# Shared experts moved into the routing in fp32, with thirteen weight pairs, four row pairs and the attention weights fetched there

**Profile.** How to read it: one execution, slowest core, us unless ns; L and a number is a source line. 1 busy time by engine, 2 the same in 40 slices (tenths; PEclk the granted TensorE clock), 3 DMA queues, 4 the chain that set the end, 5 groups by cost and what they waited for, 6 DMA issues and landing times. The chain is left out here.

```text
span 823.7 us, 18051 instructions
## 1 busy us (share of the span) xinstructions
PE 708.3 (86%) x5606; PEld 628.1 (76%) x5607; DVE 650.8 (79%) x1299; ACT 452.3 (55%) x1183; POOL 471.8 (57%) x418
## 2 busy tenths in 40 slices
PE   1701369999999999579999999999999999999993
PEld 1600159999999999468888888888888888888873
DVE  5199958666666666378889899889898898998995
ACT  1502133444444444277777677677776776776760
POOL 1100074555555551177777777776777776777760
PEclk9855579999999999899999999999999999999998
DMA  6200077999999998112112121221221221222211
GB/s 230 83 0 0 3 216 226 294 288 295 288 297 292 289 292 255 45 46 60 56 54 72 57 81 53 70 70 55 61 70 58 64 70 64 62 68 56 77 52 64
DMA packets 60355, 99.52 MB, mean 121 GB/s; under 512 B 10240, under 2 KB 35584, under 8 KB 60192
## 3 DMA queue, kind: packets, MB, share of 16 engines
q1 hardware_dynamic: 39856, 56.51, 22.3%
q0 software_dynamic: 9216, 25.18, 11.1%
q10 hardware_dynamic: 11248, 17.41, 5.6%
HBM read 77.96 MB, written 21.10 MB: 120 GB/s over the span
## 5 line engine op out<-in xcount | busy, mean ns | idle before, releaser
L761 POOL DMA_INDIRECT x_in<-xn_rows,token_of x128 | 123.3, 963 | 166.6 <-POOLq L240 76.1
L1383 POOL TENSOR_TENSOR pair_lo<-pair_f,pair_hi 128x512 fp32r<-128x512 f32 x64 | 89.9, 1404 | 68.2 <-ACT pair_hi L1235 68.2
L1326 DVE TENSOR_TENSOR w_lo<-w_f,w_hi 128x1024 fp32r<-128x1024 f32 x64 | 114.7, 1792 | 3.7 <-ACT w_hi L1213 3.6
L1205 ACT ACTIVATE w_f<-ps_s 128x1024 f32<-128x1024 f32 x64 | 65.7, 1027 | 88.9 <-PE ps_s L1065 88.8
L820 DVE TENSOR_TENSOR he<-ps_gu,gate_e 64x256 f32<-64x256 f32 x128 | 54.7, 427 | 67.1 <-ACT gate_e L739 66.1
L1395 POOL TENSOR_TENSOR q_scale<-q_var,minus_half 128x4 f32<-128x4 f32 x64 | 75.6, 1181 | 28.1 <-DVE q_var L1345 26.6
L1380 POOL TENSOR_TENSOR pair_f<-w_f 128x512 f32<-128x512 f32 x64 | 83.4, 1304 | 4.1 <-ACT w_f L1205 2.3
L1063 PE MATMUL ps_q<-wa_hi,xs_hi 128*128 128x256 f32 x256 | 76.9, 301 | 0.0
L1369 POOL DMA_INDIRECT sh_raw<-slot_y,slots x64 | 68.8, 1074 | 12.4 <-issue 12.4
L1333 DVE TENSOR_TENSOR ot_lo<-ot_f,ot_hi 128x512 fp32r<-128x512 f32 x64 | 74.6, 1166 | 1.4 <-ACT ot_hi L1229 1.4
L1168 PE MATMUL ps_acc<-wa_hi,ot_hi 128*128 128x256 f32 x256 | 71.4, 279 | 2.9 <-DVE ot_lo L1333 2.9
(11 more groups left out here) (221 smaller groups left out, 2189.2 us busy)
## 6 DMA issues: line engine op xcount, KB each, us to landing
we<-w_expert SPq DMA_DIRECT2D x128, 192.0 KB, 3.5
slot_y<-y_out ACTq DMA_DIRECT2D x64, 256.0 KB
rec_b<-rec_line SPq DMA_DIRECT2D x64, 256.0 KB, 3.2
wa_raw<-w_attn SPq DMA_DIRECT2D x16, 272.0 KB
x_sb<-x SPq DMA_DIRECT2D x8, 256.0 KB, 5.7
xn_rows<-x_sb SPq DMA_DIRECT2D x2, 1024.0 KB, 4.5
x_in<-xn_rows,token_of POOLq DMA_INDIRECT x128
x_back<-x SPq DMA_DIRECT2D x8, 256.0 KB, 3.7
```

Source lines behind the costliest of these rows:

```text
L761: nc.gpsimd.indirect_dma_start(x_in[:, i, k, :], None, xn_rows, bass.IndirectOffsetOnAxis(token_of[:, 2 * d + k:2 * d + k + 1], 0)).then_i ...
L1326: nc.vector.tensor_tensor(w_lo[:, i, :, :], w_f[:, :, :], w_hi[:, i, :, :].bitcast(F32), ALU.subtract).then_inc(w_lo_ready, 1)
L1383: nc.gpsimd.tensor_tensor(pair_lo[:, :], pair_f[:, :], pair_hi[:, :].bitcast(F32), ALU.subtract).then_inc(pair_lo_ready, 1)
```

**Timings so far.**

- median of 3 executions: 830.7 us (828.92 to 832.93)
- the profiled execution: time, span: 825.52 us, 823.7 us
- busy PE, DVE, ACT, POOL: 708.3, 650.8, 452.3, 471.8 us
- granted clock of PE over the span: 0.941
- moved by DMA: 99.52 MB, mean 121 GB/s
- POOL's idle time ahead of its first gather of rows: 76.1 us

**Reference program.**

```python
def _L0_ffn_ref(x, ...):        # B, T = 8, 256; D, E, F, K = 256, 64, 64, 4
    logits = (flat @ Wr.T).reshape(b, t, E) + 0.5 * dom[:, None, :]
    logits = logits.reshape(n, E)
    scores = jax.nn.softmax(logits, axis=-1)
    _, topk_idx = jax.lax.top_k(logits + router_bias, K)
    ...
    g = jnp.einsum('nd,edf->enf', flat, Wg)
    u = jnp.einsum('nd,edf->enf', flat, Wu)
    h = jax.nn.silu(g) * u
    hw = h * combine.T[:, :, None]
    out = jnp.einsum('enf,efd->nd', hw, Wd)
    for i in range(Sg.shape[0]):            # 2 shared experts, H = 256
        sh = jax.nn.silu(flat @ Sg[i]) * (flat @ Su[i])
        out = out + sh @ Sd[i]
    return out.reshape(b, t, d)

xn = _layernorm(x, axis=-1)
s = _L0_attn_ref(xn, ...)       # 16 heads of 128, one key and value head
g = _silu(_L0_ffn_ref(xn, ...))
return x + s * g
```

**Patch.** The shared experts run during the routing, in fp32 straight from the loaded weights and the transposed tokens: sixteen gate-and-up steps and eight down products for 256 tokens each, placed between the routing's own products on TensorE, with sixteen products on VectorE placed in its chain. The attention weights are loaded whole in the routing, the weights of the first 13 duos as soon as the owners are known, the rows of the first four when the token list is. The weights' ring has 13 places for 4. The layout of slots uses a ring of four tiles. The score exponentials and their sums move to the expert stage, whose loops are unrolled; the splitting of the attention weights stays there. The core of the diff:

```diff
+        RING = 13
+        WBUF = 4
+        early = ExitStack()
+        we = sbuf(early, "we", [P, RING, 2, WE])
+        x_in = sbuf(early, "x_in", [P, WBUF, 2, D])
...
+        def load_experts(sp, d):
+            _, experts_of = nc.values_load_multi_w_load_instructions(owners[0:1, 2 * d:2 * d + 2], engines=(mybir.EngineType.SP,), min_val=0, max_val=E - 1)
+            for k, e in enumerate(experts_of):
+                sp.dma_start(we[:, d % RING, k, :], w_expert[bass.ds(e, 1)].rearrange("e p n -> p (e n)")).then_inc(we_loaded[d % RING], 16)
+
+        def load_rows(d):
+            for k in range(2):
+                nc.gpsimd.indirect_dma_start(x_in[:, d % WBUF, k, :], None, xn_rows,
+                                             bass.IndirectOffsetOnAxis(token_of[:, 2 * d + k:2 * d + k + 1], 0)).then_inc(xe_loaded[d % WBUF], 16)
...
+                sp.dma_start(wa_raw[:, :], w_attn).then_inc(wa_loaded, 16)
+                sp.wait_ge(owners_kept, 1)
+                for d in range(RING):
+                    load_experts(sp, d)
...
-                act.wait_ge(less_ready, 1)
-                act.wait_ge(places_ready, 1)
-                for t in range(TILES):
-                    nc.scalar.activation(scores[:, t, :], raw_logits[:, t, :], ACT.Exp, bias=less_max[:, t:t + 1],
-                                         accum_out=score_sum[:, t:t + 1]).then_inc(scores_ready, 1)
+                act.wait_ge(xn_stored, 32)
+                for s in range(STEPS + 2):
+                    if s < STEPS:
+                        act.wait_ge(sg_done, s + 1)
+                        if s >= 2:
+                            act.wait_ge(shid_ready, s - 1)
+                        nc.scalar.activation(gate_s[:, s % 2, :].rearrange("p (h n) -> p h n", h=2), ps_sg[s % 2][:, :, :], ACT.Silu).then_inc(sgate_ready, 1)
+                    if s >= 3 and s % 2:
+                        g = (s - 3) // 2
+                        act.wait_ge(sy_done, g + 1)
+                        nc.scalar.activation(x_sb[:, g * TT:(g + 1) * TT, :], ps_sy[:, :, :], ACT.Copy).then_inc(sy_kept, 1)
...
+                pool.wait_ge(tokens_kept, 1)
+                for d in range(WBUF):
+                    load_rows(d)
...
+                def gate(s):
+                    b, half = s // 2, s % 2
+                    if s == 0:
+                        pe.wait_ge(sh_loaded, 16)
+                        pe.wait_ge(logits_copied, B)
+                    if s >= 2:
+                        pe.wait_ge(sgate_ready, s - 1)
+                    for q in range(2):
+                        for c in range(KC):
+                            at = c * SHC + (2 * half + q) * P
+                            last = nc.tensor.matmul(ps_sg[s % 2][:, q, :], sh_raw[:, at:at + P], xn_t[:, c, of_batch(b, N)], start=(c == 0), stop=(c == KC - 1))
+                    last.then_inc(sg_done, 1)
+
+                def up(s):
+                    b, half = s // 2, s % 2
+                    if s >= 1:
+                        pe.wait_ge(shid_ready, s)
+                    for q in range(2):
+                        for c in range(KC):
+                            at = (KC + c) * SHC + (2 * half + q) * P
+                            last = nc.tensor.matmul(ps_su[:, q, :], sh_raw[:, at:at + P], xn_t[:, c, of_batch(b, N)], start=(c == 0), stop=(c == KC - 1))
+                    last.then_inc(su_done, 1)
+
+                def gate_up(s):
+                    gate(s)
+                    up(s)
+
+                def down(g):
+                    pe.wait_ge(shid_ready, 2 * g + 2)
+                    if g >= 1:
+                        pe.wait_ge(sy_kept, g)
+                    for t in range(TT):
+                        for h in range(SH):
+                            at = 2 * KC * SHC + h * D
+                            last = nc.tensor.matmul(ps_sy[:, t, :], hid_t[:, g % 2, h, t * P:(t + 1) * P], sh_raw[:, at:at + D], start=(h == 0), stop=(h == SH - 1))
+                    last.then_inc(sy_done, 1)
+
+                def tokens(t):
+                    pe.wait_ge(slots_placed, t + 1)
+                    for k in range(TOPK):
+                        last = nc.tensor.matmul(ps_token[:, :], at_place[:, t % HOTS, k, :], in_block[:, t % HOTS, k, :],
+                                                start=(t == 0 and k == 0), stop=(t == TILES - 1 and k == TOPK - 1))
+                    last.then_inc(hots_used, 1)
+
+                gate(0)
                 pe.wait_ge(h1_ready, 1)
                 pe.wait_ge(tri_ready, 2)
                 for a in range(ND):
                     last = nc.tensor.matmul(ps_task[:, :, a], w2_rep[:, a, :], h1[:, :], start=True, stop=True)
                 last.then_inc(task_done, 1)
-
+                up(0)
                 pe.wait_ge(task_ready, 1)
                 nc.tensor.transpose(ps_task_t, task[:, :, :].rearrange("p b a -> p (b a)"), ident[:, :]).then_inc(task_turned, 1)
                 pe.wait_ge(task_kept, 1)
-                nc.tensor.matmul(ps_dom.rearrange("p b e -> p (b e)"), task_t[:, :], aff_sb[:, :], start=True, stop=True).then_inc(dom_done, 1)
-
-                pe.wait_ge(tri_ready, 2)
+                nc.tensor.matmul(ps_dom.rearrange("p b e -> p (b e)"), task_t[:, :], aff_sb, start=True, stop=True).then_inc(dom_done, 1)
+
+                gate_up(1)
+                gate_up(2)
+                down(0)
+                gate_up(3)
+                gate_up(4)
+                down(1)
                 pe.wait_ge(mask_ready, 2)
                 for h in range(2):
                     tiles = slice(h * TILES // 2, (h + 1) * TILES // 2)
                     nc.tensor.matmul(ps_rank[:, tiles, :], tri_b[:, :], mask_b[:, tiles, :], start=True, stop=False)
                     nc.tensor.matmul(ps_rank[:, tiles, :], ones_b[:, :], before_b[:, tiles, :], start=False, stop=True)
                 nc.tensor.matmul(ps_count, before_b[:, TILES, :], ones_b[:, :], start=True, stop=True).then_inc(ranked, 1)
-
+                gate(5)
                 pe.wait_ge(blocks_ready, 1)
                 nc.tensor.matmul(ps_starts, blocks_b[:, :], tri_b[0:E, 0:E], start=True, stop=True).then_inc(starts_done, 1)
+                up(5)
                 pe.wait_ge(owner_ready, 1)
                 nc.tensor.matmul(ps_owner, owner[:, :], ident[:, :], start=True, stop=True).then_inc(owners_done, 1)
-
-                for t in range(TILES):
-                    pe.wait_ge(slots_placed, t + 1)
-                    for k in range(TOPK):
-                        last = nc.tensor.matmul(ps_token[:, :], at_place[:, t, k, :], in_block[:, t, k, :],
-                                                start=(t == 0 and k == 0), stop=(t == TILES - 1 and k == TOPK - 1))
-                last.then_inc(tokens_done, 1)
+                gate_up(6)
+                down(2)
+                gate_up(7)
+                for pair, part_of_shared in enumerate((lambda: gate_up(8), lambda: down(3), lambda: gate_up(9), lambda: gate_up(10),
+                                                       lambda: down(4), lambda: gate_up(11), lambda: gate_up(12), lambda: None)):
+                    tokens(2 * pair)
+                    tokens(2 * pair + 1)
+                    part_of_shared()
+                down(5)
+                gate_up(13)
+                gate_up(14)
+                down(6)
+                gate_up(15)
+                down(7)
...
+                def shared_hid(s):
+                    g = s // 2
+                    dve.wait_ge(su_done, s + 1)
+                    dve.wait_ge(sgate_ready, s + 1)
+                    if g >= 2:
+                        dve.wait_ge(sy_done, g - 1)
+                    nc.vector.tensor_tensor(hid_t[:, g % 2, 2 * (s % 2):2 * (s % 2) + 2, :], ps_su[:, :, :],
+                                            gate_s[:, s % 2, :].rearrange("p (h n) -> p h n", h=2), ALU.mult).then_inc(shid_ready, 1)
                 then(nc.vector.tensor_tensor(choice[:, :, :], raw_logits[:, :, :], bcast(rbias_b[:, :].unsqueeze(1), [P, TILES, E]), ALU.add))
 
+                shared_hid(0)
...
+                    if t >= HOTS:
+                        dve.wait_ge(hots_used, t - HOTS + 1)
...
+                    if t in (3, 7, 9, 13, 15):
+                        shared_hid(8 + (3, 7, 9, 13, 15).index(t))
...
+                for s in range(13, STEPS):
+                    shared_hid(s)
...
+                for d in range(RING, DUOS):
+                    sp.wait_ge(y_done, d - RING + 1)
+                    load_experts(sp, d)
...
-                def shared_up(dst, at, done):
-                    for c in range(KC):
-                        w = slice(at + c * SHC, at + (c + 1) * SHC)
-                        nc.tensor.matmul(dst[:, :], xh[:, c, :], sh_hi[:, w], start=(c == 0), stop=False)
-                        nc.tensor.matmul(dst[:, :], xh[:, c, :], sh_lo[:, w], start=False, stop=False)
```

(249 more changed lines are left out.)

110 lines of the change are left out of this document (7 added, 103 removed).

**After the run.** New time over old: 0.9646, so faster.

The changed kernel takes 800.75 us (median of 4 runs, 797.65 to 808.23) against 831.64 us before: ratio 0.9646, 95% interval 0.9573 to 0.9718. The profiled execution took 797.65 us, span 795.9 us.

What follows compares the result with a forecast made beforehand. The prediction took VectorE's chain to bound the routing and DMA the expert stage afterwards. From 830.7 us it took 48 us off the stage and added 30 us of routing: about 812 us, 8 times in 10 between 796 and 826.

Steps and rivals of the forecast that it cites:

- That transfers at 290 to 300 GB/s would bound the stage afterwards: Expert stage: DMA bounds it after the change, 52.5 MB at 290 to 300 GB/s taking 175 to 181 us.
- 48 us off the stage: Expert stage: fewer bytes moved and the first wait for rows gone together take 48 us off.
- some 216 us of transfers: Expert stage before the change: about 63 MB moved at 290 to 300 GB/s, some 216 us.
- TensorE's own 2.2 to 2.5 us a pair: Expert stage: TensorE's own work falls to 2.2 to 2.5 us a pair, 140 to 160 us in all.
- The first wait of 8.2 us for gathered rows gone: Start of the expert stage: TensorE's 8.2 us wait for the first gathered rows disappears.
- 30 us more routing: Routing: shared products on TensorE and VectorE lengthen it by about 30 us, a few waits included.
- The tail of shared products behind the list of tokens: End of routing: six groups of products stand behind the last token product, about 22 us.
- The fp32 products: TensorE in the routing: 192 products of 256 columns, two records each, take 80 to 96 us at full clock.
- thirteen products of 0.69 us: VectorE's routing chain: thirteen of its sixteen added products, 0.69 us each; all sixteen 11 us, less 1.4 us saved.
- a few waits of no stated size: Routing: a few waits on TensorE's groups, included in the growth of about 30 us.
- The way to the slower side, TensorE at half clock through the routing: Routing: fp32 products take about 180 us, routing grows 75 us, kernel about 855 us; chance of slower 0.09.

**Why the prediction held in its time and failed in a step.**

The main cause: before, the expert stage had two holds at nearly the same pace, and the change lifts both. TensorE with the shared products woven in needs 3.5 us a pair (226.9 us over 64 pairs, from the first turn of gathered rows to the last copy of results), and a ring of four places for the weights lets a pair (two blocks, with two experts' weights) through only every 3.05 to 3.4 us, because a pair's load begins three pairs before its use. With the shared experts left out of the kernel before, the ring kept, the stage took 216.5 us and the kernel 821.4 us. With the shared experts moved to the routing but the ring of four kept, it took 195.3 us and the kernel 833.1 us, no better than before. With both lifted the stage takes 165.7 us and the kernel 800.75 us, although the routing takes 39.8 us more. No run gave the kernel before the deeper ring alone: that TensorE would hold it then is read from its rows, where it is never idle from 140 to 300 us.

- **That transfers at 290 to 300 GB/s would bound the stage afterwards: wrong.** This is the step that failed. The prediction took the 291 GB/s and the DMA share of 0.94 of the kernel before for a ceiling; they were the rate that TensorE and the ring let through. With nothing fetched early and a ring of 13 places the transfers ran at 364 to 388 GB/s, and with 20 MB of weights never loaded the changed stage took 164.7 us against 165.7. How far loads run ahead counted for more than how many bytes left the stage: with all bytes in the stage the kernel took 854.9 us with four places and 818.2 us with 13 (the stage 212.7 and 174.9 us), while the early fetches took 17.4 us off the stage with four places and 9.2 us with 13, and in both cases a first wait for rows of some 7 us besides.
- **48 us off the stage: too small**, it was 68.2 (234.2 to 166.0 us). The sum began from some 216 us of transfers and the 8 us wait where the stage lasted 234.2 us, and it ended at 175 to 181 us where the stage took 166.0. The pace after is 2.59 us a pair; by the rows it is that of GpSimd's issue of gathers (109 in the 140 us from 150 to 290 us, two a pair, so 2.57 us), which the prediction did not count.
- **TensorE's own 2.2 to 2.5 us a pair: borne out as a floor.** Late in the stage, where rows are there in time, TensorE starts to turn rows every 2.23 us (at 296.14 and 298.37 us).
- **The first wait of 8.2 us for gathered rows gone: right**, 0.9 us is left. With nothing fetched early and the ring of 13 filled at the start of the stage the kernel took 818.2 us against 800.75, of which 7.2 us is that first wait.
- **30 us more routing: too small**, it was 39.8. The tail of shared products behind the list of tokens, forecast at 22 us, took 20.8 (118.75 to 139.5 us). The fp32 products, forecast at 80 to 96 us, took some 83: eight records start every 1.73 us (45.70 to 47.43 us) and there are 48 such groups. The missed term is in VectorE's chain ahead of the list, 19.1 us longer: thirteen products of 0.69 us are 9.0, which was forecast, and VectorE's waits for TensorE's up products are 10.7 more, where the prediction allowed a few waits of no stated size. The view of VectorE's waits in the routing up to the list:

```profile
DVE hid_t L569 <- PE ps_su L428: 10.7, 7, 3.7
```

- **The way to the slower side, TensorE at half clock through the routing: it did not come.** The granted clock was 1.00 (2.4 GHz) from 20 to 80 us, 0.75 from 80 to 90 us and 0.91 from 90 to 100 us; before, it was 0.50 from 40 to 100 us.

The two mis-sized terms go in opposite directions (20 us more won, 10 us more paid), so the forecast of 812 us came within 11 us of 800.75 with a wrong bound in it. That it came so close is luck.

The Trainium skill, "DMA: Bandwidth & Descriptors", section "Where 436 GB/s comes from", gives about 358 GB/s as one core's share of memory and lets that side bind for transfers between memory and SBUF. The trace does not agree with it as a ceiling for this one core alone: 388 GB/s over the 50 us from 240 to 290 us, with nothing early and 13 places.

The Trainium skill, "Perfetto Trace Analysis", section "DMA Instruction — SWDGE (GPSIMD)", says that such an instruction's row ends when its descriptors are written, not when the data are there. The trace agrees: a gather's row is 0.95 us long, and with only the ring put back to four places its rows land 4.6 us after issue (median).

**What to carry to other kernels.**

Two limits can stand at the same pace, and then a trace names only the one that is reached: before a stage is called bound by transfers, compare how far ahead its loads may start with the time from a freed place to landed data, and try a deeper ring. Moving bytes out of the stage was worth less here (9 to 17 us, and the first wait) than letting its loads run further ahead (30 to 38 us). Work moved beside a chain costs more than its own time: here the hand-overs that the chain waited for came on top of it (10.7 us to 9.0), and the tail behind the chain was paid in full (20.8 us).

**What was not expected of the hardware.**

A DMA share near 0.93 did not mean that transfers were at their limit: 0.93 went with 298 GB/s with a ring of four places, and 1.02 with 364 GB/s with 13 places, for the same kinds of transfers. And gathers of 128 rows follow each other on GpSimd every 1.25 us, 0.95 us and a gap of 0.30 us, which with two a pair is more than TensorE's 2.23 us for the pair.
